# Last layer of a four-layer network on one core: the product that gives B and C moves ahead of the four step projections

## The chip, the core and the metric

The kernel runs on one core of a Trainium2 chip. The metric is the device time of one execution in microseconds. Before the change it is 4551.94 us, the median of three runs (4549.83 to 4552.5). All data are fp32.

Engine names as in the profile: PE is the matrix engine (PEld its weight loads), DVE the vector engine, ACT the scalar engine (functions by table), POOL the general engine, SP the one that issues the DMAs.

## The reference, cut to what matters

32 sequences of 64 tokens with 256 features go through four layers: attention with an MLP, a bidirectional Mamba, attention with an MLP again, and a bidirectional selective state-space layer with a gated MLP. The change touches the last one. Its core, for each of the two directions:

```python
def _ssm(h, in_w, xproj_w, dt_bias, A_log, Dskip, out_w):
    xz = h @ in_w                                  # 256 -> 2 x 512
    xs, z = jnp.split(xz, 2, axis=-1)
    xs = jax.nn.silu(xs)
    proj = xs @ xproj_w                            # 512 -> 512 + 64 + 64
    dt = jax.nn.softplus(proj[..., :512] + dt_bias)
    Bm, Cm = proj[..., 512:576], proj[..., 576:]
    A = -jnp.exp(A_log)
    # over the tokens, for each of 512 channels and 64 states:
    #   hst = hst * exp(dt_t * A) + (dt_t * x_t) * B_t
    #   y_t = sum over states of hst * C_t
    y = ys + xs * Dskip
    return y * jax.nn.silu(z) @ out_w
```

`proj` has two parts: the step `dt` (four chunks of 128 channels) and `B` with `C` (64 rows each, one chunk of 128 rows together). Behind `dt` come a bias, a softplus and a product with `xs`; behind `B` and `C` come copies and turns only.

## The kernel before, in words

Activations lie with features on the partitions and tokens along the free axis, 2048 tokens in four blocks of T = 512. The last layer goes through eight **runs**, r = 0 to 7: block by block, each forward and backward. The work that prepares a run (input projection, SiLU, step projection, softplus, products, turns) is done beside the run ahead of it. That of run 0, called r = -1, is done at the end of layer 2, beside the attention's last block.

A run is 256 **steps**: 64 states by 4 chunks of channels. In a step DVE makes one scan of 128x512 (line 2117). For it, PE turns a scaled input into one of PSUM banks 4 to 6 (lines 1078 and 1081), three steps ahead; ACT makes a decay with an exponential (line 1663), seven steps ahead, and a scaled input (line 1684; for each state one of the four is made by POOL, line 2499). Behind it POOL multiplies the states of four steps with C's row (line 2518), and PE adds the products up over the states by transposing matmuls into PSUM banks 0 to 3 (line 1097).

**Beside the steps** each engine has a generator (`beside3`), which yields the step at which its next piece is due. The order on each engine is thus a table: `pipe_jobs3(r)` (line 102) lists PE's jobs of a run in order, each with its number of matmuls and a gap behind it, and `Plan` (line 172) turns it into steps:

```python
for name, pieces, gap in jobs:
    self.at[name] = (t, pieces)
    t += (pieces - 1) * stride + 1 + gap
self.start = start
self.spread = min((end - start) / t, 1.3)
```

A piece's step is the start plus its t times the spread. For the last layer the stride is 2, the end 238; the start is 3 in r = -1 and 0, 13 in runs 1, 2, 4 and 6, and 2 in runs 3, 5 and 7. If the list gets longer, the spread gets smaller, unless it stands at its cap of 1.3. It did in r = -1, 0 and 7. The other engines' readers (`plan.read(name, n)`) come n steps behind the last matmul of a job. `pipe_steps3` (line 297) lists, for each engine, the names in the order in which it finishes them, by which the others wait for it.

Jobs that matter here: `dt0` to `dt3`, the four step projections, four matmuls of 128x512 each (helper `product`, line 822), to which DVE adds the bias (line 1927); then ACT's `softplus` (lines 1452 to 1458: a table load, the softplus over 128x2048 at line 1457, a table load back; the loads are line 1403) and two products on POOL (line 2419). `bc`, four matmuls for B and C, which ACT copies into the tile BCROW (line 1614), after an earlier row has left it. `bt` and `dtx0` to `dtx3` turn B and the products token-major (helper `turn`, line 833), and are copied by ACT and DVE. In runs 2, 4 and 6 there is also the gated MLP of a finished block, of which `down0`, four matmuls, stands between `bc` and `bt`.

In a run all these jobs share one PSUM bank, number 7: `claim` makes a job's first matmul wait until the job ahead of it has been read out. In r = -1 they go round banks 0 to 3.

**The end of layer 2.** Attention in layer 2 and r = -1 of the last layer are two generators on each engine. The attention code draws the other one ahead at fixed places, up to a named job: PE calls `ahead(None, "bc")` just in front of the last block's MLP product `up` (16 matmuls, line 1197) and `ahead(None, "dtx3")` later, ahead of `down` (16 matmuls, line 1278); ACT calls `ahead(None, "bc")` in front of the eight GELUs (line 1782, table loads around each four); DVE calls `ahead("dt3", "dtx3")` behind the normalised input of `up` (line 2304):

```python
name = second if l == 0 else last
while i == NBLK and name and pipe[l + 1]["pe"].next < pipe[l + 1]["pe"].place[f"{name}@-1"]:
    next(following)
```

SP loads the next weights of `bc` and `dt` (`x_weights`, `step_weights`) after PE has finished `bc` (lines 747 and 766).

Of the kernel before, what the change touches and what calls it, by code (L numbers as in the profile page):

```python
# [27 lines left out]
DC = DI // P  # L28
# [63 lines left out]
def closes(r):  # L92

    return 2 <= r < RUNS and r % 2 == 0
# [7 lines left out]
def pipe_jobs3(r):  # L102

    run, head = 0 <= r < RUNS, r < RUNS - 1
    jobs = []
    if r >= 3 and r % 2:
        jobs += [("down1", DC, 3)]
    if r >= 1:
        jobs += [(f"ytb{j}", 1, 3) for j in range(DC)] + [(f"out{c}", DC, 3) for c in range(KC)]
    if run:  # L110
        jobs += [("z0", KC, 3), ("z1", KC, 3)]
    if normalises(r):
        jobs += [("mean", 1, 3)]
    if run:
        jobs += [("z2", KC, 3), ("z3", KC, 3 if closes(r) else 7)]
    if normalises(r) and r % 2:
        jobs += [("var", 1, 14)]
    if head:
        jobs += [("in0", KC, 3)]
    if closes(r):  # L120
        jobs += [("var", 1, 3)]
    if head:
        jobs += [("in1", KC, 3), ("in2", KC, 3), ("in3", KC, 3 if closes(r) else 12)]
    if closes(r):
        jobs += [(f"gate{j}", KC, 3) for j in range(DC - 1)] + [("gate3", KC, 11)]
        jobs += [(f"up{j}", KC, 3) for j in range(DC)]
    if head:
        jobs += [(f"dt{j}", DC, 3) for j in range(DC)] + [("bc", DC, 3 if closes(r) else 9)]
    if closes(r):
        jobs += [("down0", DC, 5)]  # L130
    if head:
        jobs += [("bt", 1, 3)] + [(f"dtx{t}", 1, 3) for t in range(TT)]
    return jobs
# [127 lines left out]
def pipe_steps3():  # L261
    pe, act, dve, pool = [], [], [], []
    for r in range(-1, RUNS):
        run, head = 0 <= r < RUNS, r < RUNS - 1
        pe += [f"{job[0]}@{r}" for job in pipe_jobs3(r)]
        a, v, g = [], [], []
        if run:
            g += ["skip0", "skip1"]
        if r >= 1:
            a += ["yt"]  # L270
            v += ["yt"] + (["down1", "end1"] if r >= 3 and r % 2 else [])
            v += [f"ytb{j}" for j in range(DC)] + ["out0", "x0", "out1", "x1"]
        if run:
            a += ["z0", "z1"]
        if normalises(r):
            a += ["square"]
            v += ["mean"]
            g += ["added", "squares", "scaled", "h"]
        if run:
            a += ["z2", "z3"]  # L280
        if normalises(r):
            a += ["var", "rstd"]
        if normalises(r) and r % 2:
            v += ["normed"]
        to = a if copier(r, "in") == "act" else v
        if head:
            to += ["in0"]
        if closes(r):
            v += ["normed"]
        if head:  # L290
            to += ["in1", "in2", "in3"]
        if closes(r):
            a += [f"gate{j}" for j in range(DC)] + ["silu_g"]
            v += [f"up{j}" for j in range(DC)]
        a += (["silu_x"] if head else []) + (["silu_z"] if run else [])
        if head:
            a += ["softplus", "bc", "bt", "dtx0", "dtx1"]
            v += [f"dt{j}" for j in range(DC)]
            g += ["product0", "product1"]
        if closes(r):  # L300
            v += ["down0", "end0"]
        if head:
            v += ["dtx2", "dtx3"]
        for to, names in ((act, a), (dve, v), (pool, g)):
            to += [f"{n}@{r}" for n in names]

    def halves(*names):
        return [f"{n}_{i}" for n in names for i in range(2)]

    def by_half(*names):  # L310
        return [f"{n}_{i}" for i in range(2) for n in names]

    pe += halves("ytb", "out", "mean", "var", "gate", "up", "down")
    act += halves("yt", "square") + by_half("var", "rstd") + halves("silu_g")
    dve += halves("yt", "ytb") + by_half("out", "x") + halves("mean", "normed", "up") + by_half("down", "end")
    pool += halves("scaled", "h")
    return pe, act, dve, pool
# [93 lines left out]
def build(nc, a, out, c_rows):  # L411
# [4 lines left out]
    with ctx:  # L416
# [185 lines left out]
        def _(sp):  # L602
# [135 lines left out]
            def after(engine, name):  # L738
                sp.wait_ge(pipe[3][engine].semaphore, pipe[3][engine].lead(name))
# [4 lines left out]
                             X[:, :, b * T:(b + 1) * T]).then_inc(dma_out, 16)  # L744

            c_row(3, 0, BCROW[64:128, :])
            after("pe", "bc@-1")
            x_weights(1, dma_wx)
            step_weights(1, dma_wx)
            store_diagonals(3, 0)  # L750
            for p in range(RUNS * PIPES[3].states // 2):
                r, i = divmod(p, PIPES[3].states // 2)
                if i == 10 and r >= 3 and r % 2:
                    store(r // 2 - 1, r)
                if i == 29 and r + 1 < RUNS:
                    c_row(3, r + 1, BCROW[64:128, :])
                load_diagonals(3, p)
                spread_c(3, p)
                if i == 16 and r >= 1:
                    after("pe", f"out1@{r}")  # L760
                    out_weights(r, dma_wo)
                if i == 20 and r + 1 < RUNS:
                    after("pe", f"z3@{r}")
                    z_weights(r + 1, dma_wz)
                if i == 28 and r + 2 < RUNS:
                    after("pe", f"bc@{r}")
                    x_weights(r + 2, dma_wx)
                if i == 30 and r + 2 < RUNS:
                    step_weights(r + 2, dma_wx)
                if i == PIPES[3].states // 2 - 1 and r + 1 < RUNS:  # L770
                    store_diagonals(3, r + 1)
# [10 lines left out]
        def _(pe):  # L782

            def pipeline(l):
# [54 lines left out]
                def chunk(w, j):  # L839
                    return [w[:, k, j * P:(j + 1) * P] for k in range(w.shape[1])]  # L840
# [96 lines left out]
                def beside3(r):  # L937
# [51 lines left out]
                    if closes(r):  # L989
# [3 lines left out]
                        for j in range(DC):  # L993
                            yield from product(f"up{j}", [by("dve", f"up{j}")], chunk(WM3["w2"], j), h3)
                    if head:
                        for j in range(DC):
                            yield from product(f"dt{j}", [by("dve", f"dt{j}")], chunk(W3["dt"], j), xs,
                                               first(lambda: made("act", f"silu_x@{r}")))
                        yield from product("bc", [by("act", "bc")], [W3["bc"][:, k, :] for k in range(DC)], xs)
                    if closes(r):  # L1000
                        yield from down(0, r)
                    if head:
# [394 lines left out]
        def _(act):  # L1397
# [12 lines left out]
            def pipeline(l):  # L1410
# [150 lines left out]
                def beside3(r):  # L1561
# [44 lines left out]
                        f(Z3, Z3, ACT.Silu).then_inc(done("silu_z"), 1)  # L1606
                    tables(EXP_LN)
                    if head:
                        yield from softplus(r, plan, done)
                        yield plan.read("bc", 2)  # L1610
                        made("pe", f"bc@{r}")
                        if r >= 0:
                            act.wait_ge(crow_out[3], 16 * (r + 1))
                        f(BCROW, bank["bc"], ACT.Copy).then_inc(done("bc"), 1)
                        yield plan.read("bt", 2)
                        made("pe", f"bt@{r}")
                        if r >= 1:
# [1015 lines left out]
```

## Time and profile before

| | |
|---|---|
| device time, median of three | 4551.94 us (4549.83 to 4552.5) |
| the profiled execution, its own time | 4537.81 us |
| its span on the core | 4536.0 us |
| TensorE clock granted, mean | 0.984 |
| last layer, first scan of run 0 | at 2013.12 us |

One execution was recorded with the hardware profiler; all durations below come from it, and times of events are us from the start of its span. Its own time is 14.1 us below the median of the others. In a row of a timeline the first number is the start, the second the length; x40 is the number of instructions merged into the row; in brackets stands how long the engine was idle ahead of it, and what ended that. fp32 matmuls of 128x512 are recorded twice each, so x40 is 20 matmuls.

### The profile page before, as it was taken

To read this page: it belongs to the slowest core of one execution; us is meant where nothing else is said; L and a number is where in the kernel's file an instruction comes from. 1 tells how busy PE (TensorE), PEld (TensorE's weight loads), DVE (VectorE), ACT (ScalarE), POOL (GpSimd) and SP (SyncE) were. 2 spreads that over 40 slices of the span, in tenths; PEclk is the share of its full clock that TensorE was granted. 3 is DMA by queue.
4 is the path that set the end of the run, shared out by engine and by line. 5 is a ranking of instruction groups with operands and counts; after the bars stand their busy time and mean duration, and the time that the engine had idled before them with its cause. 6 is when DMAs were issued, how large, how long until landed. Compare 5 with 4: busy or idle time off the path is not lost.

```text
span 4536.0 us, 80600 instructions
## 1 busy us (share of the span) xinstructions
PE 4251.4 (94%) x31148; PEld 3452.8 (76%) x31148; DVE 4064.4 (90%) x3975; ACT 3922.4 (86%) x6120; POOL 3867.5 (85%) x1584
## 2 busy tenths in 40 slices
PE   7989899899899998999999999999999999999998
PEld 5448778778777874448888888888888888888887
DVE  6659999999999985649999999999999999999996
ACT  3559899899899974559999999999999999999995
POOL 3329999989989983329999999999998999999996
PEclk8999999999999998999999999999999999999999
DMA  4002222121121221022242232422412422323221
GB/s 164 1 14 69 57 63 65 57 57 65 57 57 65 63 82 40 1 34 73 74 89 72 91 69 75 85 70 80 85 66 77 83 80 78 78 78 63 78 75 45
DMA packets 241389, 303.31 MB, mean 67 GB/s; under 512 B 116449, under 2 KB 175713, under 8 KB 241009
## 3 DMA queue, kind: packets, MB, share of 16 engines
q1 hardware_dynamic: 241008, 298.15, 23.4%
q8 instruction: 249, 4.08, 0.4%
q14 instruction: 132, 1.07, 0.1%
HBM read 289.84 MB, written 8.26 MB: 66 GB/s over the span
## 4 chain that ended last, share of the span: by engine, by line
PE 37%; ACT 26%; DVE 13%; issue 7%; POOL 6%; DVEq 0%; POOLq 0%; ACTq 0%
PE psum L1097 11%; PE psum L1081 10%; PE psum L822 8%; DVE work L2117 7%; ACT weights_c L1663 6%; ACT work L1684 6%; ACT work L1663 5%; DVE weights_c L2117 4%; ACT weights_c L1684 3%; POOL work L2518 3%; PE psum L1197 2%; PE psum L1078 2%; POOL weights_c L2518 2%; ACT L1403 1%; ACT modulation L1663 1%
## 5 line engine op out<-in xcount | busy, mean ns | idle before, releaser
L2518 POOL TENSOR_TENSOR work<-work,weights_a 128x2048 f32<-128x2048 f32 x512 | 1981.5, 3880 | 22.8 <-DVE work L2117 22.5
L2117 DVE TENSOR_TENSOR_SCAN work<-weights_c,psum 128x512 f32<-128x512 f32 x1316 | 1506.6, 1203 | 63.5 <-PE psum L1081 48.0
L1097 PE MATMUL psum<-ident,work 128*128 128x128 f32 x8192 | 1240.3, 275 | 16.7 <-POOL work L2518 16.2
L1081 PE MATMUL psum<-ident,work 128*128 128x128 f32 x5464 | 955.2, 277 | 50.3 <-DVE weights_c L2117 15.7
L2518 POOL TENSOR_TENSOR weights_c<-weights_c,weights_a 128x2048 f32<-128x2048 f32 x256 | 992.6, 3885 | 5.5 <-DVE weights_c L2117 4.7
L1097 PEld LDWEIGHTS psum<-ident,work 128*128 128x128 f32 x8192 | 970.4, 143 | 24.1 <-POOL work L2518 23.9
L1081 PEld LDWEIGHTS psum<-ident,work 128*128 128x128 f32 x5464 | 657.5, 142 | 265.2 <-issue 147.7
L1663 ACT ACTIVATE work<-work,decay 128x504 f32<-128x504 f32 x1172 | 817.8, 707 | 47.9 <-DVE weights_c L2117 24.5
L1081 PE MATMUL psum<-ident,weights_c 128*128 128x128 f32 x4432 | 786.9, 279 | 45.3 <-DVE work L2117 30.1
L2117 DVE TENSOR_TENSOR_SCAN work<-work,psum 128x512 f32<-128x512 f32 x586 | 676.1, 1202 | 21.1 <-PE psum L1081 13.4
L2117 DVE TENSOR_TENSOR_SCAN weights_c<-work,psum 128x512 f32<-128x512 f32 x586 | 677.4, 1202 | 19.2 <-PE psum L1081 16.6
L1081 PEld LDWEIGHTS psum<-ident,weights_c 128*128 128x128 f32 x4432 | 537.2, 143 | 168.6 <-DVE work L2117 75.8
L1097 PE MATMUL psum<-ident,weights_c 128*128 128x128 f32 x4096 | 618.2, 274 | 16.6 <-POOL weights_c L2518 16.3
L1097 PEld LDWEIGHTS psum<-ident,weights_c 128*128 128x128 f32 x4096 | 481.8, 142 | 22.1 <-POOL weights_c L2518 21.8
L1684 ACT ACTIVATE work<-work 128x512 f32<-128x512 f32 x683 | 484.9, 710 | 13.5 <-PE psum L1278 13.5
L1684 ACT ACTIVATE work<-weights_a,work 128x512 f32<-128x512 f32 x683 | 485.0, 710 | 0.0
L1663 ACT ACTIVATE weights_c<-work,decay 128x504 f32<-128x504 f32 x584 | 408.5, 707 | 20.1 <-DVE work L2117 10.0
L1663 ACT ACTIVATE weights_c<-weights_a,weights_c 128x504 f32<-128x504 f32 x512 | 355.7, 706 | 59.5 <-DVE work L2117 57.5
L1663 ACT ACTIVATE weights_c<-work,weights_c 128x504 f32<-128x504 f32 x512 | 355.3, 707 | 18.9 <-DVE work L2117 17.8
L2117 DVE TENSOR_TENSOR_SCAN weights_c<-weights_c,psum 128x512 f32<-128x512 f32 x292 | 341.9, 1202 | 8.0 <-PE psum L1081 6.4
L1081 PE MATMUL psum<-ident,modulation 128*128 128x128 f32 x1024 | 281.0, 274 | 0.0
L1684 ACT ACTIVATE weights_c<-work,weights_c 128x512 f32<-128x512 f32 x384 | 272.7, 711 | 0.1
(217 smaller groups left out, 6183.4 us busy)
## 6 DMA issues: line engine op xcount, KB each, us to landing
weights_a<-c_rows SPq DMA_DIRECT2D x384, 512.0 KB, 3.7
work<-b_diagonals SPq DMA_DIRECT2D x240, 128.0 KB, 3.0
weights_c<-b_diagonals SPq DMA_DIRECT2D x112, 128.0 KB, 2.2
b_diagonals<-weights_c SPq DMA_DIRECT2D x1, 4096.0 KB, 19.4
weights_c<-in_L_cond_fwd_in_w SPq DMA_DIRECT2D x8, 512.0 KB, 5.5
weights_c<-in_L_cond_fwd_xproj_w SPq DMA_DIRECT2D x4, 1024.0 KB, 7.2
weights_c<-in_L_cond_bwd_in_w SPq DMA_DIRECT2D x8, 512.0 KB, 5.2
weights_c<-in_L_cond_bwd_xproj_w SPq DMA_DIRECT2D x4, 1024.0 KB, 7.2
```

What stands on the lines that cost most here:

```text
L822: last = nc.tensor.matmul(PS[0:rows, bank, :], weights[k], moving[k], start=(k == 0), stop=(k == len(moving) - 1))
L1078: nc.tensor.matmul(PS[:, bank, SCALED * P:T], buf["dtx"][r % 2][:, SCALED, j * P:(j + 1) * P], buf["diagonal"][:, s // 2 % 2, s % 2, :], s ...
L1081: last = nc.tensor.transpose(PS[:, bank, t * P:(t + 1) * P], buf["scaled"][s % INPUTS][t][:, j * P:(j + 1) * P], IDENT[:, :])
L1097: last = nc.tensor.matmul(PS[:, i, k * P:(k + 1) * P], flat[:, at:at + P], IDENT[:, :], start=begins and k == 0, stop=ends and k == DC - 1 ...
L1197: last = nc.tensor.matmul(PS[:, bank, :], weights[k], moving[k], start=(k == 0), stop=(k == len(moving) - 1))
L1403: act.add_instruction(mybir.InstLoadActFuncSet(name=nc.get_next_instruction_name(), engine=act.engine, act_func_set_id=which, ins=[], outs ...
L1663: f(seqs[:, :, lo:lo + SEQ - 1], dts[:, :, lo:lo + SEQ - 1], ACT.Exp, scale=rate).then_inc(ss["decay_ready"], 1)
L1684: last = f(buf["scaled"][s % INPUTS][t], buf["dtx"][r % 2][:, t, :], ACT.Copy, scale=weight)
L2117: v.tensor_tensor_scan(buf["ring"][s % RING][:, along, j], buf["decay"][q % DECAYS[l]][:, along], PS[:, 4 + q % LOOKAHEAD, along], 0.0, AL ...
L2518: g.tensor_tensor(state, state, row.unsqueeze(2).broadcast_to([P, T, DC]), ALU.mult).then_inc(ss["prod_ready"], 1)
```

## The change

It writes `bc` ahead of `dt0` to `dt3` in the list of PE's jobs and in PE's generator, and ACT's copy of it ahead of `softplus` in ACT's. The wait for the SiLU (`silu_x`), which stood at the first `dt0` matmul, goes to `bc`, now the first that needs it. The gaps that stood behind `bc` and `down0` (9 in odd runs, 5) become 16 behind `dt3` in odd runs and 12 behind `down0`. SP waits for `dt3` in place of `bc`. The `ahead` calls in the attention keep their names.

```diff
@@ pipe_jobs3
     if head:
-        jobs += [(f"dt{j}", DC, 3) for j in range(DC)] + [("bc", DC, 3 if closes(r) else 9)]
+        jobs += [("bc", DC, 3)] + [(f"dt{j}", DC, 3) for j in range(DC - 1)] + [("dt3", DC, 3 if closes(r) else 16)]
     if closes(r):
-        jobs += [("down0", DC, 5)]
+        jobs += [("down0", DC, 12 if head else 5)]
@@ pipe_steps3
-            a += ["softplus", "bc", "bt", "dtx0", "dtx1"]
+            a += ["bc", "softplus", "bt", "dtx0", "dtx1"]
@@ SP, twice
-            after("pe", "bc@-1")
+            after("pe", "dt3@-1")
...
-                    after("pe", f"bc@{r}")
+                    after("pe", f"dt3@{r}")
@@ PE, beside3
+                        yield from product("bc", [by("act", "bc")], [W3["bc"][:, k, :] for k in range(KC)], xs,
+                                           first(lambda: made("act", f"silu_x@{r}")))
                         for j in range(DC):
-                            yield from product(f"dt{j}", [by("dve", f"dt{j}")], chunk(W3["dt"], j), xs,
-                                               first(lambda: made("act", f"silu_x@{r}")))
-                        yield from product("bc", [by("act", "bc")], [W3["bc"][:, k, :] for k in range(KC)], xs)
+                            yield from product(f"dt{j}", [by("dve", f"dt{j}")], chunk(W3["dt"], j), xs)
@@ ACT, beside3
-                        yield from softplus(r, plan, done)
                         yield plan.read("bc", 2)
                         made("pe", f"bc@{r}")
                         if r >= 0:
                             act.wait_ge(crow_out[3], 16 * (r + 1))
                         f(BCROW, bank["bc"], ACT.Copy).then_inc(done("bc"), 1)
+                        yield from softplus(r, plan, done)
```

The order of instructions shows what this does at three places. First PE at the end of layer 2, where it passes into the last layer. The work,weights_c rows of line 822 are dt0 to dt3 and bc (20 together), the work,weights_a rows of line 1197 the attention's `up`, the rows of line 833 the turns bt (128x64) and dtx0 to dtx3:

```order
 L822 MATMUL psum<-normed,weights_c 128x512 x4
 L1197 MATMUL psum<-work,mean_weights 128x512
-L822 MATMUL psum<-work,weights_c 128x512 x20
+L822 MATMUL psum<-work,weights_c 128x512 x4
 L1197 MATMUL psum<-work,weights_a 128x512 x16
+L822 MATMUL psum<-work,weights_c 128x512 x16
 L833 MATMUL psum<-ident,weights_c 128x64 x4
 L833 MATMUL psum<-ident,work 128x128 x16
```

Only the four matmuls of bc still stand ahead of `up`; the sixteen of dt0 to dt3 stand behind it.

Second ACT at the same place, where line 1457 is the softplus, line 1614 (1613 after the change) the copy of bc, line 1782 the GELUs and line 1403 the table loads:

```order
 L1752 ACTIVATE work<-work 128x512
-L1403 ACT_TABLE_LOAD
-L1457 ACTIVATE work<-work 128x2048
-L1403 ACT_TABLE_LOAD
-L1614 ACTIVATE weights_c<-psum 128x512
+L1613 ACTIVATE weights_c<-psum 128x512
 L1403 ACT_TABLE_LOAD
 L1782 ACTIVATE weights_c<-psum,vectors 128x512 x4
 L1403 ACT_TABLE_LOAD x2
 L1782 ACTIVATE weights_c<-psum,vectors 128x512 x4
+L1403 ACT_TABLE_LOAD x2
+L1457 ACTIVATE work<-work 128x2048
```

The softplus went from ahead of the GELUs to behind them; only the copy of bc stayed.

Third ACT in run 2, where the preparation of run 3 stands among the decays (line 1663) and scaled inputs (line 1684). Before, the softplus (line 1457) between its two table loads, and seven steps behind it the copy of bc:

```order
L1403 ACT_TABLE_LOAD
L1457 ACTIVATE work<-work 128x2048
L1403 ACT_TABLE_LOAD
L1663 ACTIVATE weights_c<-work,decay 128x8x63
...
L1684 ACTIVATE work<-work 128x512
L1614 ACTIVATE weights_c<-psum 128x512
L1663 ACTIVATE work<-work,decay 128x8x63
```

After the change, the copy (line 1613) and, 69 rows behind it, the softplus:

```order
L1663 ACTIVATE work<-work,decay 128x8x63
L1613 ACTIVATE weights_c<-psum 128x512
L1663 ACTIVATE work<-work,decay 128x8x63
L1684 ACTIVATE work<-work 128x512
...
L1684 ACTIVATE work<-work 128x512
L1403 ACT_TABLE_LOAD
L1457 ACTIVATE work<-work 128x2048
L1403 ACT_TABLE_LOAD
```

The copy left its place behind the softplus and stands 36 steps ahead of it. By the table, in runs 2, 4 and 6 the steps were: dt0 from 157, softplus 193, bc 196 to 202, down0 from 206, bt 218; they become bc 153 to 159, dt0 from 163, softplus 197, down0 from 200, bt 219. The spread goes from 0.978 to 0.949 there, from 1.168 to 1.129 in runs 3 and 5 and from 1.172 to 1.131 in run 1; in odd runs bc goes from 195 to 144, dt0 from 148 to 155, bt from 214 to 215. Runs -1, 0 and 7 keep 1.3.

## Rows read from the trace of the kernel before

**Rows 1.** The page, part 1: busy time, share of the span, instructions of each engine.
```profile
PE 4251.4 (94%) x31148; PEld 3452.8 (76%) x31148; DVE 4064.4 (90%) x3975; ACT 3922.4 (86%) x6120; POOL 3867.5 (85%) x1584
```

**Rows 2.** Table of stretches (columns in its first row): hand-over, then run 2.
```profile
core 0: us, PE busy (x) PEld busy (x) DVE busy (x) ACT busy (x) POOL busy (x), PEclk, DMA share, GB/s
1961.30:2013.10 51.80, 48.39 (x130) 22.61 (x131) 9.76 (x19) 23.07 (x29) 6.69 (x4) 0.99 0.47 59
2618.90:2938.00 319.10, 307.35 (x2317) 264.68 (x2316) 306.88 (x292) 302.25 (x477) 305.65 (x115) 0.99 0.29 76
```

**Rows 3.** Timeline of the hand-over into the last layer (start, length, engine, line).
```profile
1961.30 17.41 PE L822 MATMUL psum<-work,weights_c 128*128 128x512 f32 x40 [0.31 <-ACT work L1603]
...
1965.11 1.22 DVE L2304 TENSOR_TENSOR work<-work,modulation 128x1024 f32<-128x1024 f32 x1
...
1975.31 0.75 DVE L1927 TENSOR_SCALAR work<-psum,vectors 128x512 f32<-128x512 f32 x1 [2.68 <-PE psum L822]
...
1976.08 1.28 ACT L1403 ACT_TABLE_LOAD   x1 [12.27 <-DVE work L1927]
...
1977.38 1.91 ACT L1457 ACTIVATE work<-work 128x2048 f32<-128x2048 f32 x1
...
1978.54 13.90 PE L1197 MATMUL psum<-work,weights_a 128*128 128x512 f32 x32
...
1979.36 4.65 POOL L2419 TENSOR_TENSOR work<-work 128x1024 f32<-128x1024 f32 x2 [40.94 <-ACT work L1457]
...
1995.40 13.90 PE L1278 MATMUL psum<-weights_c,weights_a 128*128 128x512 f32 x32
...
2009.34 1.95 ACT L1684 ACTIVATE work<-work 128x512 f32<-128x512 f32 x3 [13.50 <-PE psum L1278]
...
2013.12 4.56 DVE L2117 TENSOR_TENSOR_SCAN work<-work,psum 128x512 f32<-128x512 f32 x4 [2.29 <-PE psum L1081]
```

**Rows 4.** Timeline of a few undisturbed steps of run 0, DVE and PE.
```profile
2188.34 4.53 DVE L2117 TENSOR_TENSOR_SCAN work<-work,psum 128x512 f32<-128x512 f32 x4
...
2192.26 0.38 PE L1081 MATMUL psum<-ident,work 128*128 128x128 f32 x2
...
2192.78 1.20 DVE L2117 TENSOR_TENSOR_SCAN work<-weights_c,psum 128x512 f32<-128x512 f32 x1
...
2193.14 0.38 PE L1081 MATMUL psum<-ident,work 128*128 128x128 f32 x2
```

**Rows 5.** Timeline of run 2 where bc and `down0` meet.
```profile
2877.45 2.33 DVE L2117 TENSOR_TENSOR_SCAN weights_c<-weights_c,psum 128x512 f32<-128x512 f32 x2 [0.27 <-PE psum L1081]
...
2880.91 0.58 ACT L1614 ACTIVATE weights_c<-psum 128x512 f32<-128x512 f32 x1
...
2881.54 1.12 PE L822 MATMUL psum<-scratch,weights_c 128*128 128x512 f32 x2 [1.08 <-ACT weights_c L1614]
...
2883.14 1.22 DVE L2117 TENSOR_TENSOR_SCAN work<-work,psum 128x512 f32<-128x512 f32 x1 [1.14 <-PE psum L1081]
```

**Rows 6.** Timeline of DVE in run 1, behind the SiLUs.
```profile
2488.89 1.22 DVE L2117 TENSOR_TENSOR_SCAN work<-work,psum 128x512 f32<-128x512 f32 x1 [0.74 <-ACT work L1663]
```

**Rows 7.** Table of stretches: where PE's granted clock (PEclk) fell, and ahead of one.
```profile
1752.20:1756.20 4.00, 0.00 (x0) 0.00 (x0) 3.90 (x6) 0.00 (x0) 1.76 (x1) 1.00 0.50 124
1756.20:1773.30 17.10, 11.67 (x87) 7.38 (x88) 4.64 (x6) 4.75 (x9) 2.04 (x2) 0.50 0.66 232
2012.20:2015.60 3.40, 3.40 (x16) 3.03 (x15) 2.48 (x3) 3.40 (x7) 0.74 (x1) 0.50 0.00 0
```

**Rows 8.** Waits of runs 1 to 6 (total us, times, longest us).
```profile
DVE weights_c L2117 <- PE psum L1081: 22.5, 62, 1.2
...
DVE work L2117 <- PE psum L1081: 15.7, 40, 1.3
...
PE psum L1097 <- POOL weights_c L2518: 13.2, 15, 1.8
...
PE psum L822 <- ACT weights_c L1614: 3.1, 3, 1.1
```

More of the change, by code:

```diff
@@ L995, in beside3 @@
                     if head:
+                        yield from product("bc", [by("act", "bc")], [W3["bc"][:, k, :] for k in range(DC)], xs,
+                                           first(lambda: made("act", f"silu_x@{r}")))
                         for j in range(DC):
-                            yield from product(f"dt{j}", [by("dve", f"dt{j}")], chunk(W3["dt"], j), xs,
-                                               first(lambda: made("act", f"silu_x@{r}")))
-                        yield from product("bc", [by("act", "bc")], [W3["bc"][:, k, :] for k in range(DC)], xs)
+                            yield from product(f"dt{j}", [by("dve", f"dt{j}")], chunk(W3["dt"], j), xs)
                     if closes(r):
```

## The prediction, made before the changed kernel ran

> **What bounds the kernel now.** I read five views in this order: the page's engine shares, the table of stretches, the timeline of the hand-over into the last layer, the timelines of the last layer's runs, and the waits there. The page shows no single bound: PE is busy for 94% of the span, DVE for 90%, ACT for 86%, POOL for 85% [rows 1]. The stretches say why: in run 2 of the last layer PE, DVE, ACT and POOL are each busy for 302 to 307 of 319.1 us [rows 2]. Four engines go in lockstep and each has only some 12 to 17 us of slack a run, so a change there pays in tenths of a us. The hand-over (1961.3 to 2013.1) is different: PE is busy for 48.39 of 51.80 us, DVE for 9.76, ACT for 23.07, POOL for 6.69 [rows 2]. It is one chain of PE products, and what stops PE there moves the whole last layer.
>
> The timeline of the hand-over [rows 3] is to be read as PE's list: 20 matmuls of dt0 to dt3 and bc from 1961.30 (17.41 us, 0.87 each; the trace has two records for one matmul), 16 of the attention's `up` from 1978.54 (13.90), the turns bt and dtx, 16 of `down` from 1995.40 (13.90), and only then ACT's first scaled inputs (2009.34, after 13.50 us idle) and the first scan (2013.12). Softplus (ACT, 1977.38) and the two POOL products (1979.36, 4.65) lie wholly beside `up`: PE never waits for them.
>
> In a run, DVE starts a scan each 1.11 us (2188.34 to 2192.78 for four) and PE needs 0.88 us a step for turning inputs and adding states (2192.26 to 2193.14) [rows 4]. A matmul of a projection costs PE 0.87 on top [rows 3], so where four stand in about ten steps PE falls behind and DVE idles a little: 0.27 ahead of the scan at 2877.45 [rows 5].
>
> **The change part by part.** Nothing is added or removed: as many matmuls, copies, table loads and waits. Three things move.
>
> *The hand-over: +10.2 us.* In layer 2 the code lets the last layer's prologue run ahead "up to bc" between attention and `up`. That name now stands in front of dt0, so only bc's 4 matmuls are drawn in; the 16 of dt0 to dt3 fall behind `up`, and ACT's softplus falls behind the eight GELUs. Step by step, by [rows 3]: bc takes 4 x 0.87 = 3.5 us, to 1964.8. `up` reads the normalised input, which DVE finishes at 1965.11 + 1.22 = 1966.3 (0.1 for the semaphore: 1966.4); before, dt0 to bc covered that wait. `up` ends at 1980.3, dt3 16 x 0.87 = 13.9 later, at 1994.2. Now nothing is left on PE to hide what follows: DVE's addition of the bias (0.75, at 1975.31 before), the table load 1.28, softplus 1.91, the two products 4.65, with some 0.3 for four semaphores: 2003.1. bt and the first two dtx turns fit inside. The last two dtx turns cost 0.44 each (four transposes, half of a step's 0.88 [rows 4]), so `down` starts at 2004.0 instead of 1995.40: +8.6, of which I take 8.5. All behind it (end of the attention's residual, scaled inputs, first scan) waits in order, so it goes through to the end.
>
> PE stands still for about 6 us in that chain. What a pause does to its clock is in [rows 7]: the granted share is 0.50, 1.2 of 2.4 GHz, for 17.1 us from 1756.2, after 4 us without PE work, and for 3.4 us from 2012.2, after the pause behind `down` (to 2009.3). One such 3.4 us stretch inside `down` costs half of it, 1.7 us. I take 1.7; the ends are 0 and 8.5 (17.1 us at half rate). Sum 10.2.
>
> ACT's switch of tables is on that chain. The row shows 1.28 us a load, and softplus starts 1.30 us after its load began [rows 3]. The Trainium skill (ScalarE: Activation LUTs, What ACT_TABLE_LOAD costs) adds a drain of about 1.38 us to each load of 1.283 us; this trace shows no such drain. By that page the chain would be 1.4 us longer and the kernel at 4563.8 us.
>
> *Even runs (2, 4, 6): -2.7 us.* There `down0` takes over PSUM bank 7 from bc. ACT's copy of bc stands behind softplus and its table loads and comes at 2880.91, PE waits 1.08 us for it and DVE's next scan idles 1.14 us, where 0.27 is usual [rows 5]. PE waits so three times, 3.1 us in all [rows 8]. After the change dt0 takes over from bc, 34 steps ahead of softplus, and `down0` follows dt3, which DVE empties in time. Gain: 3 x (1.14 - 0.27) = 2.6, taken as 2.7. Ends: 0, if dt0 waits instead, and 3.4, if the three idles go whole.
>
> *All runs: +2.8 us.* The larger gaps in the table (16 behind dt3, 12 behind down0) make the list longer: 237 units instead of 230 in even runs, 209 instead of 202 in odd ones from run 3. It must fit the same 225 and 236 steps, so the spread falls from 0.978 to 0.949 and from 1.168 to 1.129 (run 1: 1.172 to 1.131), and all earlier work is packed 3% denser. Where PE is the bound (dt, bc, down0: 55 steps before, 53 now; odd 54 and 52) each step less leaves 1.11 - 0.88 = 0.23 us less scan time for the same matmuls: 2 x 0.23 x 6 runs = 2.8. Later PE waits for DVE anyway, so the slack made there is worth nothing. Ends 0 (PE not the bound there) and 5.6 (twice).
>
> *Odd runs, the new wait: +0.3 us.* dt0 at step 155 now claims the bank from ACT's copy at step 152. In odd runs ACT has just left the two SiLUs and their loads: the scan at 2488.89 idles 0.74 for a decay [rows 6]. As decays are made seven steps ahead, ACT is then six steps or so behind, 6.7 us; its slack of a whole run, 16.9 us over 256 steps [rows 2], gives back 0.07 a step, so 18 steps later it is still about 5 behind. Behind the waiting dt0 stand the turns that feed DVE. An estimate from these: the copy (at most 1 us) ends 6 us after scan 152; PE comes to dt0 after 3.3 us of scans and 0.9 of that step's work, and by up to 2 us later where it lags, as DVE has three inputs ready: 4.2 to 6.2. A wait of up to 1.8, of which the three inputs cover 2. I take 0.1 a run; end +4 in all, if nothing covers it.
>
> *At nothing:* softplus 3 to 5 steps later in runs 1 to 6, and the products with it: dtx0 stands 14 steps behind the first product's slot, which covers it; without that cover each late step costs 1.1 us a run. ACT's 0.58 for the copy, moved from behind softplus to ahead of it, frees nothing, as DVE's decays are seven ahead. SP's next weights wait for dt3 instead of bc: in the hand-over they are issued some 13 us later and used 40 steps later; store and row loads stand behind them on SP and move less than the first scan does. Run 0 keeps its spread (1.3): 0, ends -2 and +2.
>
> Sum: 10.2 - 2.7 + 2.8 + 0.3 = +10.6. The profiled execution took 4537.8 us (span 4536.0) and becomes 4548.4; the median of the runs shown is 14.1 above it, so **4562.5**.
>
> **The rivals.**
> 1. *The runs gain more than the hand-over loses (faster side).* Place: steps 192 to 224, where bc's copy and `down0` hit an ACT behind by softplus. For it: DVE waits for PE's turned inputs 22.5 + 15.7 = 38.2 us in runs 1 to 6 [rows 8], and the largest single one there is at this place [rows 5]. If two fifths of it went, 15.3, against 8.5: -6.8, 4545. It is faster than before as soon as the six runs give back more than 1.4 us each. Against: most of these idles end on PE's own matmuls, which stay. Chance 0.15.
> 2. *The clock stays at half through `down`* [rows 7]: 8.5 in place of 1.7, +17.4, 4569. Against: `down` is 16 matmuls without a pause, the stretch at 1756.2 has pauses. The Trainium skill (TensorE: Matmul & The Clock Gate, What's actually happening) has the half rate as the resting state that activity lifts, which speaks for a short stretch here. Chance 0.10.
> 3. *POOL's backlog.* PE waits for POOL's products of states, 13.2 us in 15 waits over runs 1 to 6 [rows 8]; the two products of dt come 5 steps nearer to the dtx turns in runs 0, 1, 3 and 5. If each of the four loses 2 us: +18.6, 4570. Against: dtx has 14 steps. Chance 0.08.
> 4. *The hand-over hides it after all,* so that dt0 to dt3 still stand ahead of `up`, or the first scan waits for something later: sum about 0, 4552. Against: the order of both engines. Chance 0.10.
>
> **How the numbers follow.** Forecast 0.57, rivals 0.15, 0.10, 0.08, 0.10. A measurement of this kernel tells 0.2% from no change, 9.1 us. The forecast's own spread is about 4556 to 4568, and it stands at +10.6, so two thirds of it lie above 9.1: 0.37, plus rivals 2 and 3: slower 0.55. Rival 1 lies mostly within: faster 0.07. The rest, same: 0.38. The range takes in the forecast's ends, rival 4 and most of rivals 2 and 3: 4549 to 4571.
>
> **What would show it.** Right: PE in the hand-over with bc x4, `up`, dt x16, then about 6 us idle, and a first scan at about 2023; no wait of PE for ACT's bc copy in even runs; PE-bound steps 150 to 206 a little slower. Wrong: a first scan before 2018, new waits of PE for the bc copy of over 1 us, or a run shorter or longer by over 3 us.

## The result and the profile after

The changed kernel takes **4568.19 us** (median of six, 4561.24 to 4572.92) against 4551.11 for the kernel before, timed beside it (median of six, 4549.83 to 4554.92): ratio 1.0036, 95% interval 1.0026 to 1.0046, or 17 us slower (12 to 21). (The diff shown with the change has `range(KC)` in the products of bc; both kernels have `range(DC)` there, four matmuls.)

The profiled execution took 4570.26 us, 32.5 more than the profiled one of before. That is nearly twice the ratio, so the two traces seem to hold a difference that the change did not make. By stretches: the hand-over began 2.75 us earlier (before anything changed), took 9.3 more, runs 0 to 7 took 24.3 more, and what follows the last scan 1.6 more. The first and the last of these are scatter: no experiment below changes anything ahead of the hand-over or behind the last scan, and yet over their traces the hand-over begins between 1954.21 and 1964.40, and 50.3 to 52.1 us follow the start of the last scan.

The page's engine shares of the changed kernel, to be held against [rows 1]:

```profile
PE 4267.0 (93%) x31148; PEld 3465.7 (76%) x31148; DVE 4067.9 (89%) x3975; ACT 3924.5 (86%) x6120; POOL 3867.7 (85%) x1584
```

The same instructions, and all but PE and its weight loads with the same busy time within 4 us: the time went into waits, and PE's matmuls took some 16 us more. The stretches of the changed kernel, hand-over and run 2 as in [rows 2], then PE's pause in the hand-over with the turns behind it, the part of it at half the granted clock (PEclk 0.50, 1.2 of 2.4 GHz), and such a stretch at the start of run 0:

```profile
core 0: us, PE busy (x) PEld busy (x) DVE busy (x) ACT busy (x) POOL busy (x), PEclk, DMA share, GB/s
1958.55:2019.66 61.11, 50.35 (x130) 23.87 (x131) 9.84 (x19) 23.05 (x28) 6.50 (x4) 0.94 0.44 50
2635.61:2957.74 322.13, 309.03 (x2317) 265.23 (x2316) 306.74 (x293) 301.97 (x477) 303.50 (x115) 0.98 0.29 75
1991.40:2002.60 11.20, 4.64 (x21) 3.89 (x22) 1.81 (x3) 6.05 (x6) 4.65 (x2) 0.70 1.00 166
...
1995.80:2002.60 6.80, 4.28 (x17) 3.67 (x18) 1.06 (x2) 2.46 (x4) 4.31 (x2) 0.50 1.17 135
2019.70:2026.50 6.80, 5.44 (x26) 4.83 (x25) 6.12 (x6) 6.80 (x13) 2.01 (x3) 0.50 0.01 2
```

The hand-over takes 61.11 us instead of 51.80, with PE at work for 50.35 instead of 48.39. Its timeline in the changed kernel answers to [rows 3]:

```profile
1963.64 14.00 PE L1197 MATMUL psum<-work,weights_a 128*128 128x512 f32 x32 [1.42 <-DVE work L2304]
...
1977.47 13.90 PE L822 MATMUL psum<-work,weights_c 128*128 128x512 f32 x32
...
1991.41 0.75 DVE L1927 TENSOR_SCALAR work<-psum,vectors 128x512 f32<-128x512 f32 x1 [2.68 <-PE psum L822]
1992.18 1.28 ACT L1403 ACT_TABLE_LOAD   x1 [12.52 <-DVE work L1927]
1993.48 1.91 ACT L1457 ACTIVATE work<-work 128x2048 f32<-128x2048 f32 x1
...
1995.46 4.65 POOL L2419 TENSOR_TENSOR work<-work 128x1024 f32<-128x1024 f32 x2 [59.79 <-ACT work L1457]
...
1997.95 1.94 PE L833 MATMUL psum<-ident,work 128*128 128x128 f32 x8 [6.19 <-POOL work L2419]
...
2001.99 14.22 PE L1278 MATMUL psum<-weights_c,weights_a 128*128 128x512 f32 x32
```

The order is the one forecast: `up`, then dt0 to dt3, then a chain of DVE, ACT and POOL for which PE stands still for 6.19 us, then the turns, then `down`. The waits of runs 1 to 6 in the changed kernel, to be held against [rows 8] (total us, times, longest):

```profile
DVE work L2117 <- PE psum L1081: 34.2, 73, 2.2
...
DVE weights_c L2117 <- PE psum L1081: 18.4, 48, 0.8
...
PE psum L1097 <- POOL weights_c L2518: 15.7, 18, 2.6
PE psum L1097 <- POOL work L2518: 15.3, 23, 1.9
...
DVE scratch L1902 <- PE psum L833: 7.6, 5, 3.4
...
POOL weights_c L2499 <- DMA weights_a<-c_rows: 6.5, 2, 3.6
...
PE psum L833 <- ACT work L1619: 6.2, 6, 1.7
...
POOL modulation L2499 <- DMA weights_a<-c_rows: 3.6, 2, 1.8
...
POOL work L2518 <- DMA weights_a<-c_rows: 3.2, 2, 2.1
```

PE's wait for ACT's copy of bc ahead of `down0` (3.1 us) is gone. One kind is new: PE waits in each run for ACT's copy of `bt` (line 1619), ahead of dtx0, 6.2 us in all. Another has grown: POOL waits for C's rows, which SP loads by DMA, 13.3 us in six waits, where the trace of before has this one row:

```profile
POOL weights_c L2499 <- DMA weights_a<-c_rows: 0.8, 2, 0.5
```

The experiments take the second apart first, since no edit of the change leads to it.

### The profile page after: what moved, and what is told of

The parts are those of the page before. It is cut to its first block, busy times and chain, and to the rows that moved or that the text cites. A ratio compares the mean times of both kernels' runs of the same rounds, so it can differ in the third digit from the quotient of the medians.

```text
span 4568.5 us, 80576 instructions
## 1 busy us (share of the span) xinstructions
PE 4267.0 (93%) x31148; PEld 3465.7 (76%) x31148; DVE 4067.9 (89%) x3975; ACT 3924.5 (86%) x6120; POOL 3867.7 (85%) x1584
## 4 chain that ended last, share of the span: by engine, by line
PE 37%; ACT 29%; DVE 11%; POOL 6%; issue 6%; DVEq 0%; POOLq 0%; ACTq 0%
PE psum L1097 11%; PE psum L1081 11%; PE psum L822 8%; ACT work L1684 7%; ACT weights_c L1663 7%; DVE work L2117 6%; ACT work L1663 6%; ACT weights_c L1684 3%; POOL work L2518 3%; PE psum L1197 2%; DVE weights_c L2117 2%; PE psum L1078 2%; ACT L1403 2%; ACT modulation L1663 1%; POOL weights_c L2518 1%
## 5 line engine op out<-in xcount | busy, mean ns | idle before, releaser
L1663 ACT ACTIVATE weights_c<-work,weights_c 128x504 f32<-128x504 f32 x512 | 354.6, 705 | 18.8 <-DVE work L2117 17.7
L1684 ACT ACTIVATE weights_c<-weights_a,weights_c 128x512 f32<-128x512 f32 x384 | 271.9, 708 | 0.4 <-PE psum L1081 0.4
```

Of the source, the lines that this page charges most:

```text
L1663: f(seqs[:, :, lo:lo + SEQ - 1], dts[:, :, lo:lo + SEQ - 1], ACT.Exp, scale=rate).then_inc(ss["decay_ready"], 1)
L1684: last = f(buf["scaled"][s % INPUTS][t], buf["dtx"][r % 2][:, t, :], ACT.Copy, scale=weight)
```

## The experiments

Run lengths are taken between the first scans of neighbouring runs in a trace. "Before" is timed anew beside each group of kernels, on the same chip.

### Is the rest of the difference the change at all? (e1, e9)

No edit: the kernel before, profiled again on two chips.

> The kernel before, unchanged, profiled a second time. Its profiled execution took 4537.8 us, 13.3 under the median of its other executions; the changed one's was near its median. In the first, SP's store of B onto the diagonals (8192 packets of 4 bytes, line 673) took 15.0 us to land in the last layer, in the changed one 17.2, and in layer 1, which the change does not touch, 8.3 against 9.3; behind the slower one the first row of C of each run landed 10.3 to 12.1 us after its issue instead of 7.2 to 9.3, and POOL waited 1.1 to 3.6 us for it in each run. Theory A (the store's speed belongs to the execution): the time here is near 4551, the store takes more than 15.5 us, and POOL waits for C's row by 1 us or more in most runs. Theory B (it belongs to the change): the store takes 15.0 us again, POOL waits under 0.6 us.

> The kernel before, profiled once more beside the next three. In e1 the store of B took 14.4 to 15.3 us and POOL did not wait for C's row; the chips of the first comparison and of e5 to e8 showed 16 to 17.7 us. Theory A: if before is above 4545 here, its store takes over 15.7 us, POOL waits for C's row in most runs, and DVE idles 1.5 us or more at steps 16 to 31 of runs 1, 2, 4 and 6 (0.1 to 0.8 in e1). If it is near 4538, as in e1, none of that. Theory B (the time of a chip has nothing to do with the store): the two don't go together.

e1 took 4539.18 us on a chip where before has a median of 4537.87; e9 took 4550.85 on one where it has 4545.13. The DMA issues from run 0's end to run 7 (line, count, size of each, median us from issue to landing), of before, of e1, of the changed kernel and of e9:

```profile
b_diagonals<-work SPq DMA_DIRECT2D x7, 32.0 KB, 15.0
```

```profile
b_diagonals<-work SPq DMA_DIRECT2D x7, 32.0 KB, 14.8
```

```profile
b_diagonals<-work SPq DMA_DIRECT2D x7, 32.0 KB, 17.3
```

```profile
b_diagonals<-work SPq DMA_DIRECT2D x7, 32.0 KB, 16.2
```

The same store of B takes 14.8 us on one chip and 16.2 on another in the same kernel. The changed order gives the like: 14.9 in the trace of e3, on the chip of e1, and 16.3 in that of e5, on a third chip. POOL at the start of run 2 in e9, then in the changed kernel:

```profile
2624.13 7.75 POOL L2518 TENSOR_TENSOR weights_c<-weights_c,weights_a 128x2048 f32<-128x2048 f32 x2
2633.58 1.04 POOL L2499 TENSOR_TENSOR weights_c<-work 128x512 f32<-128x512 f32 x1 [1.70 <-DMA weights_a<-c_rows]
```

```profile
2645.74 1.04 POOL L2499 TENSOR_TENSOR weights_c<-work 128x512 f32<-128x512 f32 x1 [2.86 <-DMA weights_a<-c_rows]
2646.74 3.84 POOL L2518 TENSOR_TENSOR work<-work,weights_a 128x2048 f32<-128x2048 f32 x1
```

So the kernel before has this wait too where the store is slow, and in e1 it has none. Run 1 takes 305.8 us in e1 and 310.0 in e9, run 2 takes 318.6 and 321.1. e1 by itself came out as theory B has it (14.8 us, no wait), and theory A's 4551 and 15.5 us were missed there; e9 came out as its theory A has it. Together these traces show that the store's time goes with the chip and not with the change, and the profile ahead of the prediction came from an execution with a store of 15.0 us. Its span and the changed kernel's can't be subtracted; ratios of kernels timed side by side can be read.

### Does the store hold up the rows? (e4, e6, e10)

```diff
-                sp.dma_start(on_diagonal[:, 0:PIPES[l].states, :],
-                             AHEAD[l]["b"][r % 2][:, SCALED, :].unsqueeze(2), ...
+                sp.dma_start(on_diagonal[:, part, :],            # part: 16 of 64 states
+                             AHEAD[l]["b"][r % 2][:, SCALED, part].unsqueeze(2), ...
@@ SP, last layer
                 spread_c(3, p)
+                if 0 <= i < 3:
+                    store_diagonals(3, r, i + 1)
```

with a semaphore for each piece, on which its first load and ACT's next copy of `bt` wait; in e4 and e10 applied to before, in e6 to the changed kernel.

> The kernel before with one difference: in the last layer SP's store of B onto the diagonals goes out in four pieces of 16 states, one at the end of a run and one behind each of the first three rows of C of the next run, instead of all at once. As many bytes and packets. Theory A (the rows of C queue behind the store, and POOL starts each run late by it): the first row of C of a run lands within 6 us, POOL no longer waits for it, PE waits less for POOL's products at steps 16 to 31, and the kernel is 5 to 14 us faster (4537 to 4546). Theory B (POOL's backlog comes from its two skip products and the products of dt alone): no change within 3 us.

> The changed kernel with the store of B in four pieces, as in e4. In e4 the split made the rows land in 3.6 to 4 us behind the first one and changed nothing in the time, on a chip where the store took 15 us and POOL did not wait. Theory A: where the store takes 17 us in the changed kernel, the split is worth 5 to 14 us against it; where it takes 15, nothing (within 3 us). Theory B: nothing in either case, as the pauses at steps 16 to 31 come from POOL's backlog of products alone.

> The kernel before with the store of B in four pieces (as e4), on whichever chip this is. Theory A: as much faster than before as before stands above 4538 here (about 10 us on a chip where before takes 4548, nothing where it takes 4538). Theory B: no difference within 3 us.

e4: 4540.05 against 4537.87, ratio 1.0002 (0.9993 to 1.001), on the chip of e1: nothing, where theory A had 5 to 14 us; but POOL had no wait there that the split could take away. e10, the same kernel on the chip of e9: 4540.46 against 4545.13, ratio **0.9984 (0.9975 to 0.9993)**, 7 us faster. e6: 4557.31 on a chip where the changed kernel takes 4562.93 (e5) and before 4547.77, so 5.6 us faster than the change by the medians (against before 1.0018, 1.0009 to 1.0027). In e10 the pieces land in 5.7 us, and POOL starts run 2 without a wait:

```profile
2619.27 7.71 POOL L2530 TENSOR_TENSOR weights_c<-weights_c,weights_a 128x2048 f32<-128x2048 f32 x2
2626.93 1.05 POOL L2511 TENSOR_TENSOR weights_c<-work 128x512 f32<-128x512 f32 x1
```

Between the chips of e1 and e9 before differs by 7.3 us; the split takes away all of that by the ratio, two thirds by the medians. That the effect is there where the store is slow, and absent where it is quick, supports theory A in its later form, that of e6 and e10, against B.

### Hand-over and runs apart (e2, e3, e5)

e2 writes the new order for r = -1 alone:

```diff
+        if r < 0:
+            jobs += [("bc", DC, 3)] + [(f"dt{j}", DC, 3) for j in range(DC - 1)] + [("dt3", DC, 16)]
+        else:
             jobs += [(f"dt{j}", DC, 3) for j in range(DC)] + [("bc", DC, 3 if closes(r) else 9)]
```

and the same in the two generators and in SP's first wait. e3 is the change with the prologue drawn further ahead, on PE and on ACT:

```diff
-                    ahead(None, "bc")
+                    ahead(None, "dt3")
...
-                    ahead(None, "bc")
+                    ahead(None, "softplus")
```

> The new order in r = -1 alone (bc ahead of dt0 to dt3 and of softplus at the end of layer 2, SP waiting for dt3); runs 0 to 6 keep the order and the gaps of before. Theory 1 (the hand-over carries about half of the change, the runs the rest): 9 to 10 us slower than before, 4560 to 4561, with the first scan 9 us later after the start of the hand-over. Theory 2 (the prediction: hand-over +10.2, runs about nothing): the whole 17 us of the change less some 7 of noise, so also 10, and the two differ in the next run. Theory 3 (the runs alone carry it): under 3 us.

> The changed kernel with the hand-over undone: PE draws the last layer's prologue ahead up to dt3 in front of `up` and ACT up to softplus in front of the GELUs; runs 0 to 6 as in the change. Theory 1: 7 to 8 us slower than before (4559), as the runs of the change are 1 to 3 us longer each. Theory 2 (the prediction): +0.4, 4551.5. Theory 3: +17. The even runs should again have no wait of PE for ACT's copy of bc, and lose at steps 128 to 191 what they gain at 192 to 223.

> The changed kernel itself, timed and profiled again beside the others. The hand-over alone cost +15.8 (e2; in its profile the stretch from the SiLU to the first scan took 63.17 us instead of 53.86, 9.3 more), the runs alone +10.8 (e3; of which 2.1 at the hand-over and 7.5 in the runs by its profile). Theory 1 (sum of a hand-over of 9.3 and runs of 7 to 8, the rest of the two figures being half-rate stretches of PE that both share): +15 to +19 against before on the same chip. Theory 4 (the two add up as measured): +26. If the store of B lands within 15.5 us here, POOL should not wait for C's row, and the profiled runs should add up to some 2482 us as in e3; if it takes 17, to over 2490.

e2: 4553.65 us against 4537.87, ratio 1.0033 (1.0021 to 1.0046), 15.8 us. In its trace the hand-over takes as long as in the changed kernel, so by the trace it is worth 9.3:

```profile
1964.40:2025.52 61.12, 50.37 (x130) 23.92 (x131) 9.85 (x20) 23.06 (x28) 6.50 (x4) 0.94 0.36 50
```

The hand-over takes 61.1 us in all five traces with the new order there, and 51.8 in all eight with the old one.

e3: 4548.65, ratio 1.0023 (1.0014 to 1.0032), 10.8 us. Its profiled execution, 4541.59 us, is the quickest of its eleven; in it the hand-over takes 2.1 us more than in e1 and the runs 7.5 more, while the hand-over begins 7.3 earlier. e5: 4562.93 against 4547.77 on another chip, ratio **1.0036** (1.0024 to 1.0049) again. Theory 3 is out, and theory 2 too, since the runs cost clearly more than nothing. The two parts sum to 26.6 by their medians, but the whole costs 16.3 (the ratio of e5, of 4538), so theory 1 is nearer than theory 4. The interval of e2 begins at 9.5. In its trace, 16.6 us longer than e1's, the 7.3 us outside the hand-over lie where e2 changes nothing: 2.3 ahead of it, 3.4 in the runs, 1.7 behind the last scan. Whether its median is above 9.3 by such scatter alone is not settled.

### Order and gaps in the runs (e7, e8)

```diff
@@ e7, on before
-[("bc", DC, 3 if closes(r) else 9)]
+[("bc", DC, 3 if closes(r) else 16)]
-        jobs += [("down0", DC, 5)]
+        jobs += [("down0", DC, 12 if head else 5)]
@@ e8, on the change
-[("dt3", DC, 3 if closes(r) else 16)]
+[("dt3", DC, 3 if closes(r) else 9)]
-        jobs += [("down0", DC, 12 if head else 5)]
+        jobs += [("down0", DC, 5)]
```

> The kernel before with the new gaps alone (16 behind bc in odd runs, 12 behind down0 in even ones); the order of bc, dt and softplus as before. This packs all earlier work by 3%, as in the change. Theory 1 (the prediction's +2.8 for the denser plan was too small, and it carries most of the runs' 7.5): +5 to +9. Theory 5 (the denser plan costs little, and the order carries it: dt0 to dt3 and the bias additions nearer to the SiLUs): under +3.

> The changed kernel with the old gaps (9 behind dt3 in odd runs, 5 behind down0): spread as before, softplus and its products later (dt3's last matmul six steps later in odd and even runs). Theory 1: 3 to 6 us faster than the change where the denser plan costs, so +10 to +14 against before, unless the later softplus holds up the turns dtx. Theory 6 (the gaps are what keeps the products ahead of the turns): slower than the change, +20 or more, with PE waiting for POOL's products of dt ahead of dtx0 in each run.

e7: 4559.46 against 4547.77, ratio 1.0029 (1.0018 to 1.004), 13 us slower: above theory 1's 5 to 9, though the interval begins at 8, and clear of theory 5. e8: 4559.67, ratio 1.0029 (1.0019 to 1.0039), as theory 1 has it, with the hand-over of the change (63.2 us from the SiLU to the first scan, 53.9 in e1 and e9). The median store takes 16.1 to 16.3 us in e5, e7, e8 and e9, so their runs can be compared, though e9 ran on another chip. Change of the sum of run lengths against e9, us, one trace each:

| | run 0 | odd runs 1, 3, 5 | even runs 2, 4, 6 | sum |
|---|---|---|---|---|
| new gaps alone (e7) | -0.4 | +3.5 | +5.6 | +8.7 |
| new order alone (e8) | 0.0 | +6.5 | -5.6 | +0.9 |
| both (e5) | +0.9 | +7.1 | -2.2 | +5.8 |

The order helps even runs and hurts odd ones; the gaps hurt both. In e5 the hand-over's 9.3 and the runs' 5.8 make 15.1, its median is 15.2 above before.

Not all of a cell belongs to the edit. At steps 0 to 31, where POOL waits for C's rows, and at steps 128 to 159 the times scatter: the first 32 steps of the three even runs take 119.4 us in e1 and 126.7 in e9, the same kernel. At steps 160 to 255 the even runs of the kernel before repeat within 0.1 us. There the order alone takes 3.6 us off the even runs (e8 against e9), and 3.7 in the other pair (e11 against e10); the other 2.0 of the 5.6 lie in the scattering steps. In the odd runs DVE idles 3.9 us longer there (e8 against e9, and e1 is 1.2 above e9), and 1.2 and 1.1 longer at steps 0 to 31 and 128 to 159.

### Can both kernels be beaten? (e11, e12)

Both have the split store. e11 puts bc ahead only `if closes(r)`, with the old gaps, in PE's list and generators; e12 keeps the order of before and makes the gaps smaller:

```diff
-[("bc", DC, 3 if closes(r) else 9)]
+[("bc", DC, 3)]
-        jobs += [("down0", DC, 5)]
+        jobs += [("down0", DC, 1)]
```

> The new order of bc, dt and softplus in the even runs 2, 4 and 6 alone, with the old gaps; hand-over, runs 0, 1, 3 and 5 as before; the store of B in four pieces as in e10. By e8 an even run with the new order and the old gaps is 1.1 us shorter than before once the pauses at steps 16 to 31 are taken off, so theory 1: 3 us faster than e10. Theory 5 (the order costs in even runs too): slower than e10.

> The order of before with smaller gaps (3 instead of 9 behind bc in odd runs, 1 instead of 5 behind down0 in even ones), so that the plan is 2 to 3% sparser; the store of B in four pieces as in e10. In e7 a plan denser by 3% made runs 1 to 6 some 9 us longer once the pauses at steps 16 to 31 are taken off. Theory 1 (the density costs by itself): 4 to 9 us faster than e10. Theory 6 (the gaps are needed: softplus and its products come too late for the turns dtx): 3 us slower or more, with waits of PE for POOL's products of dt.

e11: **4536.55** against 4545.13, ratio 0.9978 (0.9969 to 0.9987), 3.9 us under e10; its runs 2, 4 and 6 are 1.3, 1.1 and 0.8 us shorter than in e10. e12: 4537.23, ratio 0.9976 (0.9967 to 0.9986), 3.2 under e10. Its even runs are 6.0 us shorter together and its odd ones 6.2 longer, so neither theory holds for all runs: sparser helps where `down0` stands behind bc, and odd runs lose. There PE waits 3.1 us for ACT's copy of bc ahead of `bt`, which now follows after a gap of 3; the waits for POOL's products of dt that theory 6 named did not come, and the rest of the 6.2 is not assigned. All three are faster than the kernel before, timed beside them; the changed kernel was not timed on this chip. The lead of e11 and e12 over e10 is no larger than the scatter of e10's executions (4536.30 to 4541.71).

## Why the prediction was right, and where it was not

The direction and the range held: 4562.5 with 4549 to 4571 against 4568.19. The forecast of +10.6 is 6.5 below the measured 17.1. That the range held is luck in part: its upper end stood there for rivals 2 and 3, and neither came. What filled the place is the runs, forecast at +0.4 in sum and measured at +5.8 (e5 against e9). Step by step:

- **The hand-over, +10.2: right.** It measured 9.3. The products end 41.6 us after the hand-over began (2000.11 - 1958.55), where 41.8 was forecast, and `down` starts 43.4 after instead of 34.1, +9.3 where 8.6 was. The clock's share was put in the wrong place. It fell to 0.50 while PE stood still, from 1995.8, and was back when `down` ran: the turns took 1.94 us for two instead of 0.88, `down` 14.22 instead of 13.90. So the pause cost about 1.4 and not 1.7, most of it in the turns, and rival 2, the half rate through all of `down`, did not come: from 2002.6 the clock granted is 1.00. In the kernel before another stretch at 0.50 began ahead of the first scan (2012.2); in the changed one it begins with it (2019.7), and the first scan starts 0.4 us sooner behind `down`. Softplus started 1.30 us after its load began, as before; the drain that the Trainium skill (ScalarE: Activation LUTs, What ACT_TABLE_LOAD costs) adds is not in this trace either.
- **Even runs, -2.7: the mechanism right, the size a little low.** The wait of `down0` for ACT's copy is gone from the changed trace. The order alone takes 3.6 us off these runs at steps 160 to 255 (e8 against e9), 3.7 in the other pair (e11 against e10), where the forecast's end was 3.4.
- **All runs, denser plan, +2.8: too small by a factor of three.** The gaps alone cost 8.7 (e7). The term counted only the two steps lost where PE is the bound, in dt, bc and `down0`. In e7 DVE idles 3.8 us longer than in e9 at steps 32 to 127, ahead of that place, and 3.0 at steps 160 to 255, where PE's wait for the copy of bc grew from 3.1 to 5.2:

```profile
PE psum L822 <- ACT weights_c L1614: 5.2, 3, 1.8
```

  Density alone doesn't explain the first: in the odd runs the sparser plan of e12 idles DVE 2.6 us longer than e10 at steps 32 to 127, where the denser one of e7 costs 1.9. What decides there was not found.
- **Odd runs, +0.3: wrong, and this is the step that failed.** The order alone costs them 6.5 (e8). The forecast put the new wait at dt0, for the copy of bc; that wait is small: none in the first trace of the changed kernel, one of 0.9 us in run 5 of its second (e5), one of 0.5 in run 3 of e8. What was missed stands further on: ACT's copy of `bt` still stands behind softplus and its loads, softplus is now later, and dtx0 takes over the same PSUM bank from `bt`. In e8, of which the 6.5 comes, PE waits in runs 1 to 6 for the copy of `bt`, then, ahead of dtx1 in the odd runs, for the copy of dtx0 (line 1464), and once for the copy of bc:

```profile
PE psum L833 <- ACT work L1619: 6.1, 6, 1.7
...
PE psum L833 <- ACT work L1464: 3.2, 3, 1.2
...
PE psum L822 <- ACT weights_c L1613: 0.5, 1, 0.5
```

  Right behind the first two kinds DVE idles 0.65 to 0.91 us each time in the odd runs, 4.5 in all, where e9 has no idle time behind these turns; that covers the 3.9 net at steps 160 to 255. In the changed kernel, with its larger gaps, PE waits for the copy of `bt` 1.75, 1.59 and 1.65 us in runs 1, 3 and 5, 5.0 of the 6.2 in six waits above. PE and DVE in run 3 there:

```profile
3226.29 0.60 PE L1097 MATMUL psum<-ident,work 128*128 128x128 f32 x4
3228.48 0.66 PE L833 MATMUL psum<-ident,weights_a 128*128 128x128 f32 x4 [1.59 <-ACT work L1619]
```

```profile
3224.38 4.53 DVE L2117 TENSOR_TENSOR_SCAN weights_c<-work,psum 128x512 f32<-128x512 f32 x4
3229.72 1.22 DVE L2117 TENSOR_TENSOR_SCAN weights_c<-weights_c,psum 128x512 f32<-128x512 f32 x1 [0.81 <-PE psum L1081]
```

  That reaches DVE with 0.7 to 0.8 us a run, 2.2 in three. "At nothing", the prediction let 14 steps cover a later softplus for POOL's products, and that cover held; it did not ask what else stood behind softplus on ACT.
- **Rival 3, POOL's backlog,** is the pattern of the changed trace (PE waits for POOL's two kinds of products 31.0 us instead of 20.0), but not by the mechanism given: it comes with C's rows behind a slow store. Where the store takes 16.2 or 16.3 us the kernel before has as much (24.2 in e9) as the changed one (23.3 in e5); where it takes 14.8, before has 17.7 (e1). The gaps alone gave 30.4 (e7), which is not explained.
- **Rivals 1 and 4** are out: the runs together became longer, and the first scan came 9.3 us later after the start of the hand-over.

PE's and POOL's waits in e9, then PE's in e1 and in e5, for the comparison in rival 3:

```profile
PE psum L1097 <- POOL weights_c L2518: 14.3, 14, 2.6
PE psum L1097 <- POOL work L2518: 9.9, 15, 2.0
...
POOL weights_c L2499 <- DMA weights_a<-c_rows: 3.7, 2, 2.0
POOL work L2518 <- DMA weights_a<-c_rows: 0.9, 1, 0.9
POOL modulation L2499 <- DMA weights_a<-c_rows: 0.6, 1, 0.6
```

```profile
PE psum L1097 <- POOL weights_c L2518: 11.1, 13, 1.8
...
PE psum L1097 <- POOL work L2518: 6.6, 9, 1.5
```

```profile
PE psum L1097 <- POOL weights_c L2518: 12.9, 16, 2.6
PE psum L1097 <- POOL work L2518: 10.4, 18, 1.5
```

## What to carry to other kernels

A name that marks a place ("ahead up to bc") moves work when the list behind it is reordered: look for every use of such a name before costing the order itself. When a job is moved out from behind a slow one on an in-order engine, ask which job now stands behind the slow one and who waits for that. And before two traces are subtracted, profile the old kernel twice on different chips: here some 15 of the 32 us between the traces belonged to neither kernel.

## What the runs showed of the hardware that was not expected

The same DMA, 8192 packets of 4 bytes, took 14.8, 16.2 and 17.3 us (medians) to land in traces of e1, e9 and the changed kernel, within 1.4 us of each other in each of these traces, and in layer 1, where the store is half as large and untouched by the change, 8.2 and 9.3 us in the traces of before and after. The first row load of each of runs 1 to 7, 512 KB issued behind it, landed 7 to 9 us after issue in e1 and 10 to 12 in the changed kernel; the median row load took 3.7 and 3.8. The time of the kernel before differed likewise: medians of 4537.87, 4545.13, 4547.77 and 4551.11 on four sets of executions, with stores of 14.8 us beside the first and of 16 or more beside the others. Cut into four pieces the store lets the rows pass, and the time stayed at 4540 on both chips on which it was tried (4540.05 and 4540.46).
